# Attention scores and maxima on 64-row halves of the TensorE array, with the subtraction of the maximum as its own matmul

### What does this kernel compute?

```python
x = x + layernorm(attention(layernorm(x)))      # 16 heads of 16, causal, S = 4096
x = x + layernorm(ffn(layernorm(x)))            # ternary weights, 256 -> 1024 -> 1024 -> 1024 -> 256

scores = einsum('bhsd,bhtd->bhst', q, k) / sqrt(16)
scores = where(causal, -inf, scores)
attn = softmax(scores, axis=-1)                 # with the true maximum of each row of scores subtracted
out = einsum('bhst,bhtd->bhsd', attn, v)
```

### What was edited?

The stacks now hold the 16-row parts of q and k twice, in rows 0 to 63 and again in rows 64 to 127, without gaps. Each score tile is a 64-row matmul on one half of the array, and each side unit is a 64-row matmul on one half. The negated maxima lie in a tile of their own (`row_max`), and a second matmul of 33 rows (`ones` by `row_max`) adds them to the score tile's bank. The order on TensorE for two tiles is product 0 (rows 0-63), side unit (rows 64-127), minus-maximum 0 (0-63), product 1 (64-127), side unit (0-63), minus-maximum 1 (64-127). The columns of a quad are taken in the order 0, 2, 1, 3. PSUM is 4 banks of scores, 3 of side units and 1 of output, and the output of the upper half is copied out in four copies of 32 rows, each before the lower half's products go into the same rows; such a copy stands in the middle of ScalarE's quad. The projection stores each part of head 0 into the stacks twice as often and no longer clears the stacks; the stack of a head is loaded in two halves. The feed-forward part loads its first tile of x itself.

```diff
+HP = P // 2
 PART_Q = (0, 0, 1, 1)
 PART_K = (0, 1, 0, 1)
-TILE_STORES = 16 * (2 + 2 * len(PART_Q))
+TILE_STORES = 16 * (2 + 2 * 2 * len(PART_Q))
...
-def load_stacks(sp, qk_d, h, stack, cols, loaded):
-
-    for quad in range(len(PART_Q)):
-        to = slice(quad * Q4, quad * Q4 + DK)
-        for st, part, row in zip(stack, (PART_Q[quad], PART_K[quad]), (h * DK, h * DK + D)):
-            sp.dma_start(st[to, cols].bitcast(F32), qk_d[part, bass.ds(row, DK), cols]).then_inc(loaded, 16)
-
+def load_queries(sp, qk_d, h, st, cols, loaded):
+
+    for n in range(P // Q4):
+        one = qk_d[n % 2, h * DK:(h + 1) * DK, cols]
+        sp.dma_start(st[n * Q4:(n + 1) * Q4, cols].bitcast(F32),
+                     one.unsqueeze(0).to_broadcast([2] + list(one.shape))).then_inc(loaded, 16)
+
+
+def load_keys(sp, qk_d, h, st, cols, loaded):
+
+    for n in range(P // Q4):
+        sp.dma_start(st[n * Q4:(n + 1) * Q4, cols].bitcast(F32),
+                     qk_d[:, D + h * DK:D + (h + 1) * DK, cols]).then_inc(loaded, 16)
...
-                    if t == 0 or t == NT - 1:
-                        sp.wait_ge(cleared, CLEARS + (PIECES + 3 * NT if t else 0))
-
-                    for quad in range(len(PART_Q)):
-                        to = slice(quad * Q4, quad * Q4 + DK)
-                        for st, part, m in zip(stacks[0], (PART_Q[quad], PART_K[quad]), (0, KD)):
-                            sp.dma_start(st[to, t * TOK:(t + 1) * TOK].bitcast(F32),
-                                         (hi, lo)[part][0:DK, u, m].bitcast(F32)).then_inc(qk_stored[u], 16)
+                    for base in (0, HP):
+                        for quad in range(len(PART_Q)):
+                            to = slice(base + quad * DK, base + (quad + 1) * DK)
+                            for st, part, m in zip(stacks[0], (PART_Q[quad], PART_K[quad]), (0, KD)):
+                                sp.dma_start(st[to, t * TOK:(t + 1) * TOK].bitcast(F32),
+                                             (hi, lo)[part][0:DK, u, m].bitcast(F32)).then_inc(qk_stored[u], 16)
...
-                clear(stacks[0])
                 for n in range(PIECES):
                     chain.link(pool.memset(v_all[:, n * TOK:min((n + 1) * TOK, V_COLUMNS)], 1.0))
-                clear(stacks[1])
...
+COPIES = CB + 1
+LATER = CB * CB * NT
+ORDER = (0, 2, 1, 3)
 
 MASKED = [sum(on_diagonal(*tile_of(n, c)[1:]) for n in range(g + 1) for c in range(CB)) for g in range(NQ)]
-PSUM_SCORES, N_SCORES = 0, 3
-PSUM_SIDE, N_SIDE = 3, 3
-PSUM_OUT = 6
+PSUM_SCORES, N_SCORES = 0, 4
+PSUM_SIDE, N_SIDE = 4, 3
+PSUM_BITS = 6
+PSUM_OUT = 7
...
+                def load_rows(half, index):
                     hold(sp, side_used, index + 1, passed)
-                    q_st = stacks[u][0]
-                    at = (1 - half) * (S // 2)
                     for part in range(2):
-                        row = q_st[M_ROW + part:M_ROW + part + 1, at:at + S // 2]
-                        sp.dma_start(row.bitcast(F32),
-                                     neg_rows[part * (NB // 2):(part + 1) * (NB // 2), half].bitcast(F32)
-                                     ).then_inc(rows_loaded, 16)
-
-                def store(h, half, columns, copies):
-                    hold(sp, out_copied, h * 2 + copies, passed)
+                        for pair in range(2):
+                            group = 1 - pair if half == 0 else pair
+                            at = part * (NB // 2) + pair * 2 * CB
+                            sp.dma_start(row_max[group * HP + part:group * HP + part + 1,
+                                                 half * 2:half * 2 + 2].bitcast(F32),
+                                         neg_rows[at:at + 2 * CB, half].bitcast(F32)).then_inc(rows_loaded, 16)
+
+                def store(h, half, columns, copied):
+                    hold(sp, out_copied, h * COPIES + copied, passed)
...
+                def load_stack(h, at):
+
+                    cols = slice(at * (S // 2), (at + 1) * (S // 2))
+                    load_keys(sp, qk_d, h, stacks[h % 2][1], cols, stack_loaded[1 - at])
+                    load_queries(sp, qk_d, h, stacks[h % 2][0], cols, stack_loaded[1 - at])
 
                 def head(h, u):
-                    if not is_last(h):
-                        if is_first(h):
-                            for t in (NT - 2, NT - 1):
-                                odd, count = tile_kept(t)
-                                sp.wait_ge(qk_stored[odd], count)
-                        else:
-                            hold(sp, scores_made, h * TILES, passed)
-                        load_stacks(sp, qk_d, h + 1, stacks[1 - u], slice(0, S), stack_loaded)
-                    if is_last(h):
+                    own, following = [n for n, x in enumerate(SIDE) if x[-1][0] == "turn"]
+                    if h == 0:
+                        for t in (NT - 2, NT - 1):
+                            odd, count = tile_kept(t)
+                            sp.wait_ge(qk_stored[odd], count)
+                        for at in (1, 0):
+                            load_stack(1, at)
+                    elif h < H - 1:
+                        hold(sp, scores_made, h * TILES, passed)
+                        load_stack(h + 1, 0)
+                    else:
                         hold(sp, values_made, h * NQ, passed)
-                        load_weight(LATE_WEIGHT)
-                    if not is_first(h):
-                        store(h - 1, 1, range(CB), 2)
-                    for n, (_, (kind, ahead, half)) in enumerate(SIDE):
-                        if kind != "turn" or not unit_kept(SIDE[n][1], h):
-                            continue
-                        load_rows((u + ahead) % 2, half, side_index(h, n))
-                        if is_first(h) and ahead == 0:
-                            load_ffn()
-                    if not is_last(h):
-                        store(h, 0, range(CB), 1)
+                        load_weight("h2")
+                    if h > 0:
+                        store(h - 1, 1, range(CB), CB + 1)
+                    load_rows(1, side_index(h, own))
+                    if h == 0:
+                        load_ffn()
+                    if h < H - 1:
+                        store(h, 0, range(CB), CB)
+                        hold(sp, scores_made, h * TILES + LATER, passed)
+                        load_rows(0, side_index(h, following))
+                        if h < H - 2:
+                            load_stack(h + 2, 1)
...
+                chain = Chain(pool, constants, 0)
+                chain.link(pool.memset(row_max[:].bitcast(F32), 0.0))
+                chain.link(pool.memset(ones[:].bitcast(F32), 0.0))
+                for group in range(2):
+                    chain.link(pool.memset(ones[group * HP:group * HP + 2].bitcast(F32), 1.0))
...
+                            if i == 0:
 
                                 wait(act, values_made, h * NQ + (g - 2))
+                            if i == CB // 2:
+                                if g == 1 and h > 0:
+                                    copy_out(h - 1, 1, slice(0, P), NQ)
+                                for turned in range(CB):
+                                    if g == CB * (NT - turned) + 1:
+                                        copy_out(h, 0, slice(turned * Q4, (turned + 1) * Q4), g - 1)
...
+                def side(unit, group, h, index):
 
                     kind, ahead, what = unit
-                    wait(pe, side_used, free)
+                    bank = side_bank(index)
+                    wait(pe, side_used, index - (N_SIDE - 1))
                     if kind == "max":
-                        q_st, k_st = stacks[(u + ahead) % 2]
+                        q_st, k_st = stacks[(h + ahead) % 2]
+                        rows = slice(group * HP, (group + 1) * HP)
                         for sb_, t0, w, col in what:
-                            mm = nc.tensor.matmul(ps[:, bank, col:col + w], q_st[0:K_MAX, sb_ * P:(sb_ + 1) * P],
-                                                  k_st[0:K_MAX, t0:t0 + w], start=True, stop=True)
+                            mm = nc.tensor.matmul(ps[:, bank, col:col + w], q_st[rows, sb_ * P:(sb_ + 1) * P],
+                                                  k_st[rows, t0:t0 + w], start=True, stop=True)
...
+                        if h == 0:
                             pe.wait_ge(v_done, NT * CB // 2 + CB // 2)
-                        wait(pe, out_copied, h * 2 - 1)
-                    if tile_of(g, CB - 1) == (1, CB - 1, 0):
-                        wait(pe, out_copied, h * 2)
+                        wait(pe, out_copied, h * COPIES)
+                    for c in range(CB):
+                        if g == CB * (NT - c):
+                            pe.wait_ge(out_copied, h * COPIES + (CB - c))
                     pe.wait_ge(probs_made, h * TILES + (g + 1) * CB)
                     if any(on_diagonal(*tile_of(g, c)[1:]) for c in range(CB)):
```

(174 more changed lines are left out.)

21 lines of the change are left out of this document (6 added, 15 removed).

### What does the profiler show before the change?

One profiled execution on the slowest core, in us unless ns is written; L12 is line 12 of the kernel. 1 busy time (PEld: TensorE's weight loads), 2 busy tenths in 40 slices (PEclk: granted clock), 3 DMA queues, 4 the chain that ended last, 5 costly groups with the idle time before them and its releaser, 6 DMA issues. The chain is left out here.

```text
span 2586.1 us, 37806 instructions
## 1 busy us (share of the span) xinstructions
PE 2527.9 (98%) x12866; PEld 1535.8 (59%) x12866; DVE 1914.1 (74%) x4321; ACT 1410.2 (55%) x2729; POOL 180.9 (7%) x582
## 2 busy tenths in 40 slices
PE   7999999999999999999999999999979999999998
PEld 4545555555555555555555555554368888888887
DVE  6798888888888888888888888887455675557553
ACT  2216666666666666666666666666733233324331
POOL 5000100100101001010010100101100000000000
PEclk9859999999999999999999999999989999999999
DMA  5753303203032030330302303021010110011000
GB/s 176 263 142 135 38 1 38 32 7 38 2 37 36 3 38 3 36 38 1 38 7 32 38 1 38 12 27 71 18 29 25 33 31 11 25 34 33 9 1 17
DMA packets 43640, 103.30 MB, mean 40 GB/s; under 512 B 10384, under 2 KB 25232, under 8 KB 40720
## 3 DMA queue, kind: packets, MB, share of 16 engines
q1 hardware_dynamic: 43456, 100.95, 19.1%
HBM read 72.86 MB, written 36.96 MB: 42 GB/s over the span
## 5 line engine op out<-in xcount | busy, mean ns | idle before, releaser
L665 DVE TENSOR_REDUCE a_part_max<-ps 128x1 f32<-128x512 f32 (+3 forms) x2176 | 1277.7, 639 | 288.7 <-PE ps L745 284.8
L632 ACT ACTIVATE a_probs<-ps 128x512 f32<-128x512 f32 (+3 forms) x2304 | 1128.2, 565 | 619.8 <-PE ps L788 616.6
L788 PE MATMUL ps<-q_stack,k_stack 128*128 128x512 f32 (+3 forms) x2304 | 922.3, 411 | 7.5 <-ACT a_probs L632 5.8
L745 PE MATMUL ps<-k_stack,q_stack 112*128 112x512 f32 (+3 forms) x2304 | 864.9, 399 | 10.9 <-DVE a_part_max L721 5.2
L788 PEld LDWEIGHTS ps<-q_stack,k_stack 128*128 128x128 f32 x2304 | 428.2, 189 | 556.9 <-ACT a_probs L632 469.8
L769 PE MATMUL ps<-a_probs,v_all 128*32 128x512 f32 (+3 forms) x4608 | 592.8, 569 | 0.0
L745 PEld LDWEIGHTS ps<-k_stack,q_stack 112*128 112x128 f32 x2304 | 445.2, 195 | 128.1 <-DVE a_part_max L665 29.4
L1172 PE MATMUL ps<-q_stack,ffn_h 128*128 128x512 f32 x1024 | 400.7, 391 | 0.0
L1172 PE MATMUL ps<-k_stack,ffn_h 128*128 128x512 f32 x1024 | 398.7, 389 | 0.0
L609 POOL TENSOR_SCALAR_AFFINE_SELECT a_probs<-a_probs 128x128 f32<-128x128 f32 x512 | 146.2, 293 | 1692.2 <-ACT a_probs L632 1688.6
L1172 PEld LDWEIGHTS ps<-q_stack,ffn_h 128*128 128x128 f32 x1024 | 192.2, 188 | 40.0
(11 more groups left out here) (82 smaller groups left out, 1129.4 us busy)
## 6 DMA issues: line engine op xcount, KB each, us to landing
q_stack<-qk_parts SPq DMA_DIRECT2D x60, 256.0 KB, 10.8
k_stack<-qk_parts SPq DMA_DIRECT2D x60, 256.0 KB, 12.5
qk_parts<-p_hi SPq DMA_DIRECT2D x8, 1024.0 KB, 4.4
qk_parts<-p_lo SPq DMA_DIRECT2D x8, 1024.0 KB, 7.5
ffn_h<-raw_h SPq DMA_DIRECT2D x2, 4096.0 KB, 15.1
p_xin<-in_x SPq DMA_DIRECT2D x8, 512.0 KB, 8.7
front_x<-in_x SPq DMA_DIRECT2D x8, 512.0 KB, 4.0
attn_rows<-values SPq DMA_DIRECT2D x128, 32.0 KB
```

Of the source, the lines that this page charges most:

```text
L632: nc.scalar.activation(probs[:, n % N_PROBS, c0:TOK], ps[:, PSUM_SCORES + n % N_SCORES, c0:TOK], ACT.Exp, scale=SCALE).then_inc(probs_made, 1)
L665: last = nc.vector.tensor_reduce(part_max[:, sb_, t0 // TOK:t0 // TOK + 1], ps[:, bank, col:col + w - on], AX.X, ALU.max)
L745: mm = nc.tensor.matmul(ps[:, bank, col:col + w], q_st[0:K_MAX, sb_ * P:(sb_ + 1) * P], k_st[0:K_MAX, t0:t0 + w], start=True, stop=True)
L788: nc.tensor.matmul(ps[:, PSUM_SCORES + n % N_SCORES, c0:TOK], k_st[:, kb * P:(kb + 1) * P], q_st[:, j * TOK + c0:(j + 1) * TOK], start=Tru ...
```

### What were the times without the change?

| what | us |
|---|---|
| median of 3 runs (lowest, highest) | 2586.42 (2586.14, 2587.32) |
| the profiled execution, its own time | 2587.93 |
| its span in the profile | 2586.1 |
| PE busy | 2527.9 (98%) |
| PEld (weight loads) busy | 1535.8 (59%) |
| DVE busy | 1914.1 (74%) |
| ACT busy | 1410.2 (55%) |
| POOL busy | 180.9 (7%) |

### What happened to the run time?

Slower: a run takes 21.6% more time than it did.

The changed kernel takes 3147.16 us (median; 3144.3 to 3149.43) where the kernel before takes 2586.87 us in the same comparison: ratio 1.2165, interval 1.2144 to 1.2186. It is 560 us slower. The forecast was 2426 us.

A forecast was written before the change was run, and what follows sets the result against it. TensorE was taken to pace attention, with DVE close behind. From 2586 us, 165 came off for 15 heads and 5 were added for the last head and the late x load: 2426 us, range 2375 to 2530 us.

The forecast's parts named there:

- step on overlapping halves: Attention quads on TensorE: matmuls on different halves run together, six slots instead of eight, taking 0.47 us off a quad, to 2.59 us.
- strongest way to a slower time: Attention quads: weight loads of the halves don't overlap, 0.38 us a slot, about 2795 us in all; slower overall 0.11.
- size of a head's gain: Attention: a head goes from 110.2 us to about 99 us, 11 less, or 165 us over 15 heads.
- TensorE and VectorE waiting for each other: Attention heads: TensorE's need of about 94 us is near DVE's 90.4 us, so mutual waits add 3 us a head.
- about even: Projection: it loses its clears and gains stores, with about no net change in time.
- late load of x: Feed-forward part: loading its first tile of x late costs 2 us.
- term for the single output bank: Attention: values wait for a mid-quad output copy five times a head, some 0.9 us each, partly hidden, so 2 us a head.

### Why was the prediction wrong?

**The main cause, which the prediction didn't have: the form of the stack loads.** The change loads each block of 32 stack rows by one transfer whose pattern has an outermost dimension of 2, two copies of the queries or two parts of the keys. These transfers ran on two of the 16 DMA engines: in a stall where nothing else ran, two packets were in flight in 97% of the time, the DMA share was 0.13 and the rate 53 GB/s. A head needs 4.2 MB of them, twice what it needed before, and needs the first half 22 us after its start. They took 83 us, from 1072.5 to 1155.2 us of the span, and TensorE waited for them twice a head, 515 us in all. Issued as blocks of 16 rows, the same bytes moved at 127 GB/s with all engines busy, those waits vanished, and the kernel took 2571 instead of 3147 us: 576 us from this alone, more than the whole loss of 560. About 515 us of it are waits, and the other 60 us fit the granted clock, which fell to half, 1.2 of 2.4 GHz, in the stalls and stayed there for some microseconds after each. The Trainium skill, "DMA: Bandwidth & Descriptors", section "Rules for kernel authors", says that an outermost dimension of fewer than 16 confines a transfer to at most that many engines, and gives a leading broadcast of copies as its example; by that rule these loads use two engines, and the trace agrees, with a share of 0.13. This is the step that failed: the prediction summed up the operations on the engines and put the new loads at nothing, without a reason, although both new patterns, with a leading 2, stood in the diff. In their place the runs showed 576 us.

**The step on overlapping halves was right in kind, a little large in size.** The prediction said that two 64-row matmuls on different halves run together, so that six slots replace eight. The trace shows pairs that start within 10 ns of each other and slots 0.23 us apart in the middle of a quad. The six slots of a quad took 1.72 us where 1.60 were forecast and the eight before took 2.07. Its strongest way to a slower time, weight loads that don't overlap so that a slot costs 0.38 us, didn't happen. The Trainium skill, "TensorEngine Tiling (Array Packing)", section "Key Properties", says that different tiles can load weights and multiply in parallel; the trace agrees, with both loads and both matmuls of a pair starting at 1081.01 us.

**The size of a head's gain was too large.** The prediction took a head before as 110.2 us, from a count of diagonal blocks in a stretch, 12.2 heads. These blocks don't lie evenly in a head, so that count is off at the edges. The transposes of the last maxima, once a head at 208.6 and at 1810.5 us, give 106.8 us a head before. With the loads and the order of the transfers mended a head takes 99.3 us (1724.5 less 234.8, by 15). So the head came out at the 99 us that were forecast, but the gain is 7.5 us, not 11: 112 us in 15 heads instead of 165. That the 99 us fit is luck: a base 3.4 us too long and a gain 3.5 us too large cancel. A full quad takes 2.71 us where 2.59 was forecast. The forecast also held 3 us a head for TensorE and VectorE waiting for each other. TensorE's matmuls show no such wait in the heads of the mended kernel, but its weight loads waited for VectorE's maxima 420 times, at most 0.3 us and 122 us in all; how much of that reached the matmuls stays open.

**The start of a head was missed.** The maxima of the next head come into their rows by transfers that the change puts behind eight stores on SyncE's queue, and these stores wait for the last of the four new copies. So each head began with 2.8 us of waiting, and the granted clock was at 0.50 for 9 us after it. With the loads already in blocks of 16 rows, issuing these transfers first took 73 us off: 41 us of waits, and the other 32 us fit the clock, which then stayed at 1.00.

**The projection was not "about even".** It was said to lose its clears and gain stores at no cost. SyncE issues a store every 0.63 us, and with 16 a tile instead of eight this issuing became the pace of the stage, some 14.5 us a tile. With eight of the stores left out of the kernel with both mends, it took 28.5 us less, and the attention began at 181 us of the span again instead of 210. That run also left out their bytes, but with all stores the DMA engines were less busy (0.73, 219 GB/s) than with half of them (0.79, 255 GB/s), so the bytes were not the limit. The late load of x, priced at 2 us, cost nothing that shows: what follows the attention took 0.5 us less. Having ScalarE issue the second eight cost 9 us more, because it held up ScalarE's own work.

**The term for the single output bank was near.** Forecast were 2 us a head of waits for the copies; the trace has 44.7 us in all, 2.8 a head. No run took them away by themselves.

**The sum.** From 3147 us, 576 come off with the form of the loads, 73 with the order of the transfers and 28.5 with half the stores: 2469 us. The last 28.5 us are a measure of a cost and not a mend, as that kernel leaves out stores that it needs. The 2469 us are 118 us below the kernel before, what the array part gave with its single output bank and its extra matmuls, and it is 43 us above the forecast: the heads saved 53 us less than forecast, the parts before and behind them some 10 us more. Had the three costs been priced, the forecast for the change as it stood would have been a slower kernel. What a doubled load in the old order of use would cost, and the slow form with the old bytes, wasn't run.

### What carries over to other kernels?

When a change alters the layout of a tile, price the transfers that fill it before the matmuls that read it: count the bytes, the outermost dimension of each pattern, and the time until first use. A transfer that had room can become the pace of the kernel through its form alone; a DMA share of 0.13 in a stall, as here, is two engines of 16, and says so at a glance. Work that a sequencer issues in order, stores ahead of a small transfer that an engine waits for, or twice as many small stores, is a cost even where no byte is in anyone's way.

### What did the runs show of the hardware that was not expected?

- Two DMA engines moved 53 GB/s, about 26 each; 16 engines moved 127 GB/s of the same data in rows of the same length, 8 each. A packet of 8 KB took 0.31 us in the first case and 1.02 us in the second. Splitting the loads gave 2.4 times the rate, not 8 times; what limited it is open.
- A wait of about 3 us at a head's start was followed by 9 us at a granted clock of 0.50, with TensorE busy for 8.74 of these 9 us. Waits of 1.0 us at most for the copies left the clock at 1.00 in the kernel without that wait. Here a short wait seems to have cost nearly as much again through the clock, about 32 us beside 41.
- In the run in which ScalarE issued half of the projection's stack stores, it took 0.5 to 2.5 us to issue one of 32 KB, where SyncE's took 0.51 to 0.59 us. The longest came a few us after SyncE had issued its own transfers for the tile; the cause is open.
